# Splitting the first two weight pieces by halves, with products of ones ahead of them, in a fused attention kernel

**Trace summary.** One profiled execution on the slowest core, in us unless ns is written; L12 is line 12 of the kernel. 1 busy time (PEld: TensorE's weight loads), 2 busy tenths in 40 slices (PEclk: granted clock), 3 DMA queues, 4 the chain that ended last, 5 costly groups with the idle time before them and its releaser, 6 DMA issues.

```text
span 1300.3 us, 18971 instructions
## 1 busy us (share of the span) xinstructions
PE 1267.5 (97%) x7296; PEld 1089.4 (84%) x7296; DVE 783.2 (60%) x2187; ACT 600.4 (46%) x1422; POOL 243.8 (19%) x218
## 2 busy tenths in 40 slices
PE   7999999999999999999999999999999999999897
PEld 5998989898989898887789898989898985545696
DVE  3656565656566666667676776655555579843243
ACT  4444444444445444545544444444444443525363
POOL 2111102020202020224220202011111106110164
PEclk9999999999999999999999999999999999999899
DMA  5110101010101111104230110201011135582253
GB/s 170 49 33 17 50 17 49 17 50 17 49 17 49 33 49 39 44 9 146 89 100 31 33 33 13 68 24 36 31 33 33 34 113 175 180 297 88 101 195 134
DMA packets 62411, 89.33 MB, mean 69 GB/s; under 512 B 3233, under 2 KB 36001, under 8 KB 62321
## 3 DMA queue, kind: packets, MB, share of 16 engines
q1 hardware_dynamic: 61904, 86.81, 20.1%
q0 software_dynamic: 416, 1.31, 0.3%
HBM read 79.20 MB, written 8.91 MB: 68 GB/s over the span
## 4 chain that ended last, share of the span: by engine, by line
PE 89%; DVE 5%; ACT 3%; DMA 1%; issue 1%; POOL 1%; SPq 0%; POOLq 0%; ACTq 0%
PE proj L983 42%; PE y L983 13%; PE s L983 10%; PE o L983 9%; PE tp L1063 5%; PE proj L991 4%; PE s L991 2%; DVE arena L1453 2%; ACT arena L1254 1%; PE o L991 1%; ACT prob L1292 1%; DVE products L1564 1%; DVE prob L1488 1%; DVE yacc L1540 1%; DMA wraw<-in_L_attn_Wq 0%
## 5 line engine op out<-in xcount | busy, mean ns | idle before, releaser
L983 PE MATMUL proj<-arena 128*128 128x256 f32 (+1 forms) x3408 | 625.5, 332 | 7.8 <-DVE arena L1453 6.9
L983 PEld LDWEIGHTS proj<-arena 128*128 128x128 f32 x3408 | 521.2, 190 | 66.5 <-DVE arena L1453 9.1
L1292 ACT ACTIVATE prob<-prob,stat 128x384 f32<-128x384 f32 (+1 forms) x256 | 151.0, 590 | 427.5 <-DVE stat L1488 427.5
L1764 POOL TENSOR_TENSOR arena<-wraw,arena 128x1024 fp32r<-128x1024 f32 x75 | 181.4, 2428 | 830.7 <-ACT arena L1254 810.5
L1453 DVE TENSOR_TENSOR arena<-proj,arena 128x512 fp32r<-128x512 f32 (+1 forms) x256 | 142.6, 558 | 273.7 <-ACT arena L1254 270.9
L983 PE MATMUL y<-arena 128*128 128x512 f32 x810 | 211.7, 397 | 0.3 <-DVE yacc L1540 0.3
L1453 DVE TENSOR_TENSOR arena<-tp,arena 128x384 fp32r<-128x384 f32 (+2 forms) x258 | 134.8, 523 | 100.8 <-ACT arena L1254 100.6
L983 PE MATMUL o<-arena 128*128 128x256 f32 (+2 forms) x960 | 194.8, 322 | 0.0
L983 PE MATMUL s<-arena 128*128 128x384 f32 (+2 forms) x870 | 191.1, 333 | 2.7 <-DVE arena L1453 2.7
L1254 ACT ACTIVATE arena<-proj 128x512 fp32r<-128x512 f32 (+1 forms) x256 | 124.1, 485 | 122.0 <-PE proj L983 119.0
L983 PEld LDWEIGHTS y<-arena 128*128 128x128 f32 x810 | 147.2, 189 | 24.9 <-DVE yacc L1540 0.7
(11 more groups left out here) (156 smaller groups left out, 684.4 us busy)
## 6 DMA issues: line engine op xcount, KB each, us to landing
wraw<-in_L_attn_Wq SPq DMA_DIRECT2D x16, 512.0 KB, 3.4
wraw<-in_L_attn_Wk SPq DMA_DIRECT2D x16, 512.0 KB, 3.3
wraw<-in_L_attn_Wv SPq DMA_DIRECT2D x16, 512.0 KB, 3.4
wraw<-in_L_attn_Wo SPq DMA_DIRECT2D x16, 512.0 KB, 3.7
late<-in_L_ffn_wq SPq DMA_DIRECT2D x16, 512.0 KB, 5.8
late<-in_L_ffn_wo SPq DMA_DIRECT2D x16, 512.0 KB, 4.8
yacc<-in_L_attn_hidden_states SPq DMA_DIRECT2D x16, 256.0 KB, 3.0
y_dram<-yacc SPq DMA_DIRECT2D x16, 256.0 KB, 3.0
```

Of the source, the lines that this page charges most:

```text
L983: ins = e.matmul(out_ap, l[a], r[b], start=first and i == 0 and j == 0, stop=final and i == n - 1 and j == 2, skip_group_check=skip)
L1292: e.activation(prob[s][:, 0:n], prob[s][:, 0:n], ACT.Exp, bias=stat[:, 4 * s + 1:4 * s + 2], scale=-1.0, accum_out=stat[:, 4 * s + 2:4 * s ...
L1764: e.tensor_tensor(lo, wraw[n % RAW_SLOTS][:], hi.bitcast(F32), ALU.subtract).then_inc(*G_.inc("wsplit", n, "lo"))
```

**Old kernel.**

| what | before |
|---|---|
| time, median of three (lowest to highest) | 1298.99 us (1298.98 to 1300.22) |
| profiled execution: own time, span of the trace | 1302.11 us, 1300.3 us |
| mean granted clock of TensorE | 0.995 |
| TensorE products busy (PE) | 1267.5 us, 97% |
| TensorE weight loads busy (PEld) | 1089.4 us, 84% |
| VectorE, ScalarE, GpSimd busy | 783.2, 600.4, 243.8 us |
| chain that ended last, share of TensorE | 89% |

**Computes.**

```python
x = layernorm(x + attn(x, Wq, Wk, Wv, Wo))      # x: 2 x 1024 x 512, 16 heads of 128, banded mask
x = layernorm(x + ffn_block(x, ...))            # routes 128 of 1024 rows of each batch through a block

def attn(x, Wq, Wk, Wv, Wo):
    q, k, v = (split_heads(x @ W) for W in (Wq, Wk, Wv))
    scores = einsum('bhsd,bhtd->bhst', q, k) * 128 ** -0.5 + mask     # |block_i - block_j| <= 2, blocks of 64
    out = einsum('bhst,bhtd->bhsd', softmax(scores), v)
    return merge_heads(out) @ Wo
```

**Modification.** The first two pieces (Wq and Wk of the first two heads) are loaded and split in two halves of 256 KB, each with a semaphore of its own, and the first half of a projection waits for the first half of the piece alone. TensorE multiplies tiles of ones (128 x 128, bf16) into bank y, and nothing reads the products: 18 of them ahead of the first turn, 6 after the second, 36 after the fourth. All of tiles 4 to 7 are turned, and the Wv piece is split, ahead of the first projection of k in the list. In the first loop step a half of the second k projection stands ahead of the scores and no longer behind them. The ones are written first on VectorE.

```diff
+FIRSTS = 2
+WARM = (18, 6, 36)
@@ load_next
-                raw_loaded[n % RAW_SLOTS].plan(n)
-                job("wload", n)
+                if n < FIRSTS:
+                    for half in range(2):
+                        first_loaded[2 * n + half].plan(n)
+                        job("wloadhalf", n, half)
+                else:
+                    raw_loaded[n % RAW_SLOTS].plan(n)
+                    job("wload", n)
@@ split_loaded
-                job("wsplit", n, split_on[n])
+                if n < FIRSTS:
+                    for half in range(2):
+                        job("wfirst", n, half)
+                else:
+                    job("wsplit", n, split_on[n])
@@ the schedule
         job("router")
+        job("warm", 0)
         for t, to in enumerate(("tp", "s0", "s1", "o0")):
             turn_x(0, t, to)
+            if t % 2 == 1:
+                job("warm", 1 + t // 2)
         need("q", 0, 0)
         need("k", 0, 0)
         put(project_qk(0, "q", 0))
-        turn_x(0, 4, "o1")
-        turn_x(0, 5, "y")
-        put(project_qk(0, "k", 0, "proj1"))
-        turn_x(0, 6, "tp")
-        turn_x(0, 7, "o0")
+        for t, to in zip(range(4, TT), ("o1", "y", "tp", "o0")):
+            turn_x(0, t, to)
         lo_engine[0] = lambda n: "G"
         need("v", 0, 0)
+        put(project_qk(0, "k", 0, "proj1"))
...
-                ahead = i == 3 or i % 2 == 1 and NG <= G < NG + 4
+                ahead = u == 0 or i == 3 or i % 2 == 1 and NG <= G < NG + 4
+                if u == 0:
+                    qk_gen = project_qk(H, "k", 1)
                 if ahead:
                     next(qk_gen, None)
                 scores(H, i)
-                if i == 0:
+                if i == 0 and u > 0:
                     qk_gen = project_qk(H, "k", 1)
@@ TensorE
+                if kind == "warm":
+                    pe.wait_ge(*V_.at("const", "ones"))
+                    for _ in range(WARM[key[0]]):
+                        e.matmul(bank["y"][:, 0:P], ones_bf[:], ones_bf[:], start=True, stop=True)
...
                     if kind == "qkfirst":
-                        pe.wait_ge(*split(which, b, h // HG))
+                        if number[which, b, h // HG] < FIRSTS:
+                            pe.wait_ge(*V_.at("wfirst", number[which, b, h // HG], 0, "lo"))
+                        else:
+                            pe.wait_ge(*split(which, b, h // HG))
...
                     else:
+                        pe.wait_ge(*split(which, b, h // HG))
@@ ScalarE
+                elif kind == "wfirst":
+                    n, half = key
+                    act.wait_ge(*first_loaded[2 * n + half].at(n))
+                    hi_part(of_half(wsp[slot_of[n]][0], half), of_half(wraw[n], half), "wfirst", n, half)
@@ VectorE
+            e.memset(ones_bf[:], 1.0).then_inc(*V_.inc("const", "ones"))
...
+                elif kind == "wfirst":
+                    n, half = key
+                    hi, lo = (of_half(z, half) for z in wsp[slot_of[n]])
+                    lo_part(lo, of_half(wraw[n], half), hi, "wfirst", n, half)
@@ SyncE
+                elif kind == "wloadhalf":
+                    n, half = key
+                    src = of_half(stream[n][1], half, KT)
+                    e.dma_start(of_half(wraw[n], half).rearrange("p (k n) -> p k n", k=KT // 2), src
+                                ).then_inc(first_loaded[2 * n + half].sem, 16)
```

More of the change, by code:

```diff
@@ L316, in build @@
         G_ = Steps(semaphore("gpsimd_step"))
+        first_loaded = [Landings(semaphore(f"first_loaded{i}")) for i in range(2 * FIRSTS)]
         raw_loaded = [Landings(semaphore(f"raw_loaded{i}")) for i in range(RAW_SLOTS)]
@@ L332, in build @@
         SIGNALS = dict(
-            const=dict(V=("zeros", "masks", "small"), G=("ident0", "ident", "filled", "small")),
+            const=dict(V=("ones", "zeros", "masks", "small"), G=("ident0", "ident", "filled", "small")),
             turn=dict(T=("made",), S=("hi",), V=("lo",)),
@@ L343, in build @@
             wsplitV=dict(S=("hi",), V=("lo",)),
+            wfirst=dict(S=("hi",), V=("lo",)),
+            warm=dict(),
             wsplitG=dict(S=("hi",), G=("lo",)),
@@ L960, in split @@
             n = number[key]
+            if n < FIRSTS:
+                return V_.at("wfirst", n, 1, "lo")
             return (G_ if split_on[n] == "G" else V_).at("wsplit", n, "lo")
@@ L974, in last_columns, with of_half @@
             return slice(t * P, (t + n) * P), slice(t % 4 * P, (t % 4 + n) * P)
+        def of_half(piece, half, n=PIECE):
+            return piece[:, half * n // 2:(half + 1) * n // 2]
         def three_passes(e, out_ap, pairs, first, final, skip=False):
@@ L997, in tensor_program @@
             for kind, *key in program["T"]:
-                if kind == "turn":
+                if kind == "warm":
+                    pe.wait_ge(*V_.at("const", "ones"))
+                    for _ in range(WARM[key[0]]):
+                        e.matmul(bank["y"][:, 0:P], ones_bf[:], ones_bf[:], start=True, stop=True)
+                elif kind == "turn":
                     b, t = key
@@ L1459, in vector_program @@
             e.memset(neg_half[:], -0.5)
-            e.memset(counts[:], 0.0)
-            after(e.memset(ones_bf[:], 1.0), "const", "small")
+            after(e.memset(counts[:], 0.0), "const", "small")
             for kind, *key in program["V"]:
@@ L1845, in sync_program @@
                         m = n - RAW_SLOTS
-                        sp.wait_ge(*(G_ if split_on[m] == "G" else V_).at("wsplit", m, "lo"))
+                        sp.wait_ge(*(V_.at("wfirst", m, 1, "lo") if m < FIRSTS else
+                                     (G_ if split_on[m] == "G" else V_).at("wsplit", m, "lo")))
                     src = stream[n][1]
```

**Forecast.** The prediction took TensorE as the bound from the first v projection on; starting that at 20.3 instead of 25.75 us gained 5.4 us, less 0.4 made 5.0, so 1294.0 us was likeliest, range 1291.8 to 1297.0.

**Outcome.** Change in run time: -0.41%.

| what | before | after |
|---|---|---|
| time, median (lowest to highest), six runs each | 1299.38 us (1298.98 to 1301.37) | 1295.47 us (1293.51 to 1296.06) |
| ratio, 95% interval | | 0.9959 (0.9949 to 0.9969) |
| profiled execution: own time, span | 1302.11, 1300.3 us | 1295.61, 1293.8 us |
| first v projection starts | 25.75 us | 19.34 us |

Of some 1,300 us the ratio is 5.3 us, with 4.0 to 6.6 as its interval. The two medians lie only 3.9 us apart, a ratio of 0.9970; how the 0.9959 is formed from the executions isn't on record, so the gain in time is known as some 4 to 5 us. The first v projection moved by 6.4 us, the span of the profiled execution by 6.5. The profiled execution of the kernel before is a long one: 1302.11 us is 2.7 above its median, while that of the kernel after is 0.1 above its own.

The account below looks back on a forecast made before the run.

Parts of the forecast that it names:

- The time moves by as much as the first v projection moves: Whole kernel: from the first v projection on TensorE is nearly always busy, so its 5.4 us gain becomes the kernel's.
- q begins near 9.9 us and takes 3.0: Early stage: the q projection begins near 9.9 us and, if the ones bring the full rate, ends at 12.9.
- the risk that the ones stand in the way: Early stage: ones don't raise the rate and delay q to 11.7 us; with load waits of 2 us, 1299.5 us.
- Four turns at 0.6 us each: Behind the q projection: four turns at 0.6 us each end at 15.3 us, and k at 18.3.
- The v projection at 20.3 us: End of the early stage: the first v projection starts at 20.3 and not 25.75 us, 5.4 us gained.
- The Wv split starts near 17.0 and ends at 19.4, and holds nothing: GpSimd, behind the turns: the Wv split takes 2.39 us and no longer holds up the v projection.
- k's split hides: Ahead of the first scores: k's split, 0.60 and 0.69 us, ends near 19.6 us, before scores near 20.3.
- 0.4 us off for ones that end late and later tiles: Early stage: 0.4 us taken off the 5.4 for late ones and tiles 4 to 7 landing later, leaving 5.0.
- The rival explanation: Early stage: ones worth nothing; without them the v projection starts within 0.5 us of 19.3. No chance was given.

**Why the prediction held, and where its sum was off.**

The change made the kernel faster because the first 26 us had three separate losses on one chain, and it shortened all three. Behind them nothing takes the gain away: from the start of the first v projection to a group of twelve products near 1,055 us it took between 1033.73 and 1034.10 us, in the kernels before and after and in the six with one or two of the parts. The first v projection started at 19.34 us and not at 25.75. The 6.41 us are, from the two traces:

- **2.50 us by the order**, the largest part by a little. From the end of the q projection to the first v projection it took 8.85 us and now takes 6.35. In the four kernels with the old order it was 8.76 to 8.85, in the four with the new one 6.35 to 6.38. With the old order TensorE stood idle three times, 0.63 us for the scores' operands, 0.51 for the low parts of the second half of x, and 0.88 for GpSimd's split of Wv, 2.02 us together; with the new one turns (transposes of x tiles) and k products lie over these delays.
- **2.47 us by the products of ones.** The twelve products of the q projection took 5.49 us and now take 3.02. Without ones the four kernels took 4.61 to 5.49, with ones 3.02 to 3.04, so 1.6 to 2.5 us is what this part gives from run to run. The 4.61 came where the higher level was there when q began, behind 2.04 or 2.89 us of idle time, and the granted clock read 0.50 over most of it. Taking the ones alone out of the changed kernel moved the v projection from 19.34 to 21.56 us.
- **1.44 us by the halves and the landing of the loads.** 0.89 of it is firm: from the start of Wq's high part to the first product it took 2.37 us and now takes 1.48 (whole 2.36 or 2.37, halves 1.48 to 1.60, in four kernels each). The other 0.55, a high part that starts at 8.49 and not at 9.04 us, can't be put down to the halves for sure. ScalarE waited for the whole Wq piece in three of four kernels, 0.53, 0.53 and 0.19 us, and for the first half in none of four; but the x tiles ahead of it land at times that scatter too. In time the halves alone brought 2.0 us (0.5 to 3.4).

The Trainium skill's page "TensorE: Matmul & The Clock Gate", under "Part 1: The HAM clock gate", states that the half rate of 1.2 GHz is the default state and that activity releases it. The traces agree: in the kernel before, four turns at 6.81 us, ahead of the 3.53 us of idle time, took 1.06 us and were at the low level already, and the q products behind it took 457 ns each, against 252 ns behind the ones. The same page, under "Wait — 56ns, not 53.3ns?", has 426.7 and 215.7 ns from start to start for 512 columns and 106.7 and 55.6 for 128. Here the q products lay 440 ns apart before (twelve in 5.28 us, up to the next turn) and 238 after (2.86 us), somewhat above the page's figures; the ones took 117 and 60 ns each by the lengths of their rows, which include the last one's end.

Point by point:

- *The time moves by as much as the first v projection moves.* It held for a thousand microseconds: 6.38 us at 1,055 us for 6.41 at the start. That the spans then differ by 6.5 us is in part chance. By 1,205 us the kernel before had lost 0.9 us more, with its granted clock at 0.50 about 1,087 us, and it lost 0.5 at 1,220; the one after then lost 1.3 us in 96 products.
- *q begins near 9.9 us and takes 3.0.* Measured 9.97 and 3.02. The halves and the ones were sized right, and so was the risk that the ones stand in the way: they ended with the low part, and held nothing.
- *Four turns at 0.6 us each.* This step failed. The length of a row of four, 0.60 us, holds the end of its last product, over which the next one already runs; the starts in a row lie 0.44 us apart (12.83, 13.27, 13.71, 14.14), and the k products began at 14.50 and not 15.3 us. A group's length is no pitch.
- *The v projection at 20.3 us.* It came at 19.34: 0.8 us by the turns, the other 0.16 by the same mistake in the k products and the scores, which took 4.39 us for 4.5 and 0.45 for 0.5.
- *The Wv split starts near 17.0 and ends at 19.4, and holds nothing.* Measured 16.68 and 19.08: right, but by a quarter of a microsecond only.
- *k's split hides.* All but: its low part ended at 18.83 us, the half projection beside it covered it but for some 0.5 us of idle weight loading, and the scores began at 18.89, less than 0.1 us late for TensorE's products.
- *0.4 us off for ones that end late and later tiles.* Neither showed: the ones ended at 9.96, and TensorE turned tiles 4 to 7 without a wait.

So the sum should have said 6.4 us by the traces, where it said 5.4 and then 5.0. The comparison gave 5.3 (4.0 to 6.6), the medians 3.9, and the time of 1295.47 us lay inside the range of 1291.8 to 1297.0, 1.5 above its point. That 5.0 lies nearer to both than 6.4 does is luck and no merit of the sum. One reason can be argued and isn't shown: the traced execution of the kernel before, 2.7 us above its median, also has a slow start. Its q starts at 11.41 us, while kernels with whole pieces had 10.69, 10.83 and 11.54, and takes 5.49, while others without ones had 4.61. With 10.83 and 4.61 and its own 8.85 behind them, an estimate from these rows, its v projection would start at 24.3 us, and 5.0 us would be gained.

The rival explanation, that the gain came from less waiting alone and the ones were idle show, fell with the two runs that isolate them: alone they brought the v projection forward by 2.42 us, and taken out they cost 2.22. What stays open is which of the 60 products of ones are needed; fewer weren't tried. In each of the four kernels with ones, four turns ahead of the last 36 already took 0.63 to 0.66 us and not 1.06, so the level was up before these 36 ran.

**What to carry to other kernels.**

Early in a kernel that is bound by TensorE, add up the chain to the first product behind which TensorE never waits again, and cut it at every kind of delay: the rate (products of ones while loads are under way), the latency of the first operand (load and split it in halves), and the order (work whose operands are there, in front of work that waits for a slow engine). Here these were 2.5, 1.4 and 2.5 us of 1,299 in the traces, and they added up there, since each ruled a stretch of its own. For such sums take the distance between starts as the price of a group of products, not the length of its row.

**What the runs showed of the hardware.**

The granted clock doesn't always tell TensorE's two levels here. These stretches of 1.4 us of TensorE (us, busy, products, granted clock, DMA share, GB/s), of the kernel before,

```profile
11.40:12.80 1.40, 1.39 (x3) 1.00 1.08 366
17.60:19.00 1.40, 1.40 (x9) 1.00 0.00 0
```

and of the one after,

```profile
10.00:11.40 1.40, 1.40 (x6) 1.00 1.05 399
```

are all at a granted 1.00, though 3 products of 512 columns fit into the first, at the lower level, and 6 and 9 into the others (the 9 hold turns too, and some records may be missing). In none of the eight traces did the granted clock read 0.50 while the first turns ran at the lower level (four in 1.06 to 1.12 us). Where the reading did fall later, it agreed with the products: it was 0.50 from 11.4 to 14.9 us with the order alone and from 10.3 to 13.7 with the halves alone, and the q projection took 4.61 us in both, between the 5.49 and the 3.02 of the two levels. Early in a kernel the level must be read from the products' own lengths. The Trainium skill's page "TensorE: Matmul & The Clock Gate" warns, under "Seeing it yourself", that the recorded events of this gate can't be fully trusted.

Idle time of 1.19 and 1.52 us between the ones and the q projection didn't cost the higher level (3.02 us for the q projection both times). Behind 2.04 and 2.89 us the level fell, and only after the products had started again, 1.0 and 0.6 us into them. What holds it or lets it fall isn't shown beyond that.

The granted clock does fall late in the kernel, in a stretch that the change doesn't touch, and that blurs differences of a microsecond between single executions. The same 96 products there took 13.14 us in the kernel before, 14.42 in the one after and 13.21 in the one without ones. In the kernel after,

```profile
1214.32 14.42 PE L1008 MATMUL proj<-arena 128*128 128x256 f32 x96 [1.41 <-DVE arena L1492]
```

and without ones:

```profile
1216.12 13.21 PE L1008 MATMUL proj<-arena 128*128 128x256 f32 x96 [1.41 <-DVE arena L1492]
```

In stretches of 1 us the granted clock read 0.50 for the first 3.1 us of these products before, for 6.0 after and for 3.3 without ones, and 1.00 behind that. At 1216 us the kernel without ones was 1.8 us behind, and its span was 0.6 us longer: 1.2 us went in this stretch. So the span of one trace can't rank parts of 1 to 2 us; starts in the trace, ahead of the noise, can.

The landing of the same loads moved by itself: ScalarE started the high part of a whole Wq piece at 8.32, 9.04 and 9.17 us in three kernels, each time released by the load, 0.85 us apart; in a fourth, at 8.47 us, it didn't wait for the load.
